# Gates of the later rounds by transfers into 128 partitions, ups on six banks, low parts of the weights on VectorE

## The chip, the cores and the metric

One Trainium2 chip, one of its cores. The metric is the device time of one execution in microseconds (us). PE is TensorE, DVE VectorE, ACT ScalarE, POOL GpSimd, SP SyncE.

## The reference

A small transformer of two blocks over 2 x 512 tokens of width 128. Block 0 has a compressed memory and a mixture of 8 experts, block 1 a cross attention and a mixture of 160 experts. The change touches only the last part, this mixture over all 1024 tokens:

```python
logits = x @ router_w.T + expert_bias[None, :]
probs = jax.nn.sigmoid(logits)
top_w, top_idx = jax.lax.top_k(probs, TOP_K)          # 8 of 160
top_w = top_w / (sum(top_w) + 1e-09) * ROUTED_SCALE
combine = zeros((T, 160)).at[arange(T)[:, None], top_idx].set(top_w)
h1 = jax.nn.silu(jnp.einsum('th,eih->eti', x, w_gate))    # 64 wide per expert
h1w = h1 * combine.T[:, :, None]
routed = jnp.einsum('eti,ehi->th', h1w, w_down)
```

plus a shared expert. Every expert is computed for every token; the gate is zero where it was not chosen.

## The kernel before, in words

The mixture runs in 20 rounds of eight experts, that is four pairs. A pair's two experts, 64 wide each, fill the 128 partitions. A round has four units: two pairs for one half of the tokens (512 columns), the other two pairs, and the same for the other half. A unit has two ups (`up1`, one PSUM bank each), two silus on ACT (`silu1`, L873), one multiplication by the gates on DVE (`weigh1`, L1261, over 1024 columns), the high part on ACT (`high1`, L879), the low part on DVE (`low1`, L1265), and two downs on PE (`down1`), which add up in banks 6 and 7 over all rounds. Every product is three matmuls (L1305 to L1307): high by high, high by low, low by high, in fp32r.

PE's order is written out by hand: 14 ups ahead (`LEAD1` = 7 units), then 40 steps k of four ups (three in the steps of `CATCH_UP`: 2 to 9, 33, 34) alternating with the four downs of units 2k-2 and 2k-1. ACT's and DVE's orders follow the same steps; on DVE a step is `weigh1` of two units, then `low1` of both. A unit's gates must stand in all 64 partitions of each expert. They come in two ways:

- In rounds 0, 4, 8, 12 and 16 (`r % KT == 0`) PE makes them from `combT1`, which holds the gates of 40 experts in three bf16 parts, with a matrix of ones and zeros, `sel1` (`gates1`, L1666, four matmuls of 30 rows for each half of the tokens), into banks 2 to 5, and `weigh1` reads them in PSUM. Around such a step the ups keep to banks 0 and 1 (`gate_steps`).
- In the other rounds SP reads them from `gate_dram`, to which the 120 rows of `gate_rows` were stored once (L505), with two transfers for each half of the tokens: one into partitions 0 to 63, one into 64 to 127 (`spread_gates`, L495), each [64, 4, 512] with the source repeated over the 64 partitions. Three slots (`turned`, `more_room`, half of `gate1`), used in turn; a slot waits for the units that read it.

The weights of a round are one load of 0.5 MB into one of two `raw` buffers (`load_weights`, L481). Up to round 4 POOL splits them (`split1`, L555 and L558). From round 5 on (`SCALAR_FROM`) ACT makes the high parts (`high_ups`, L888; `high_downs`, L897) and POOL subtracts (`low_weights1`, L588 and L591). `up1` waits for `l1_up_split`, `down1` for `l1_down_split`, and SP's next load into that `raw` for `l1_down_split`. SP issues in program order: for each round the spread of one half, the weights of four rounds ahead, the spread of the other half.

`place_ups` is a planner in the program: it gives each up the bank that was used longest ago among those allowed in its step, the earlier up whose silu it waits for, and, in the banks of gates, for which units' `weigh1` it waits.

## Time and profile before

| | us |
|---|---|
| median of three runs | 415.8 |
| the runs | 415.63, 415.80, 419.34 |
| profiled execution, its own time | 417.55 |
| profiled execution, span | 415.8 |
| granted clock of PE, share of full speed | 0.996 |

The span goes from the first instruction to the last; an execution's own time has what lies around it as well. The page has busy times by engine, slices of the span, queues, the chain that ended last, groups of instructions and transfers. A timeline row has the start, the duration, engine, line, operation, output and inputs, and in brackets how long the engine had been idle and who released it. The start of the next row shows that instructions on one engine overlap a little. The mixture of 160 experts begins with the first `weigh1` at 181.62 us.

### The profile page before, as it was taken

What the parts mean: (1) busy time and instruction counts of PE and PEld (TensorE: products, weight loads), DVE (VectorE), ACT (ScalarE), POOL (GpSimd) and SP (SyncE); (2) the same over time, 40 slices, a digit from 0 to 9 for tenths busy, and PEclk for the clock granted to TensorE, in tenths of its full rate; (3) what the DMA queues carried; (4) which work ended last, traced back from release to release, by engine and by line L of the source; (5) the groups of instructions that cost most, each with busy time, mean ns of one, the idle gap of its engine ahead of it and who ended that gap; (6) DMA issues with size and microseconds to landing.
All of it is one profiled execution on the core that took longest, in us unless ns stands there. A gap on an engine that the chain in (4) does not pass through costs nothing.

```text
span 415.8 us, 5445 instructions
## 1 busy us (share of the span) xinstructions
PE 387.0 (93%) x1740; PEld 284.8 (68%) x1740; DVE 350.5 (84%) x482; ACT 271.2 (65%) x418; POOL 134.1 (32%) x126
## 2 busy tenths in 40 slices
PE   0799999999799899999998999999999999999996
PEld 0687767676564346577876777778887788778884
DVE  2878878877895647887999999989999899999996
ACT  1652545554356664887866767788877787786772
POOL 3144456632012595341131133324322143320000
PEclk9989999999999999999999999999999999999999
DMA  6401111112012023029996698569896789981821
GB/s 186 155 2 38 38 41 38 38 57 101 1 25 52 2 102 103 0 79 218 220 223 169 150 226 210 129 151 196 195 203 161 167 196 225 210 166 51 188 66 51
DMA packets 26300, 50.20 MB, mean 121 GB/s; under 512 B 2447, under 2 KB 6567, under 8 KB 26271
## 3 DMA queue, kind: packets, MB, share of 16 engines
q1 hardware_dynamic: 24759, 47.99, 49.3%
q10 hardware_dynamic: 1512, 1.86, 1.5%
q8 instruction: 14, 0.23, 0.3%
q14 instruction: 15, 0.12, 0.1%
HBM read 48.04 MB, written 1.02 MB: 118 GB/s over the span
## 4 chain that ended last, share of the span: by engine, by line
PE 51%; DVE 20%; issue 15%; ACT 10%; ACTq 1%; DMA 1%; DVEq 0%; POOL 0%; POOLq 0%
PE psum L1305 14%; PE psum L1307 12%; PE psum L1306 12%; DVE hw L1261 5%; DVE values_room L1261 4%; DVE stacks L1265 3%; ACT par_hi L879 3%; ACT stacks L879 2%; PE psum L1508 2%; PE psum L1475 2%; PE psum L1315 2%; PE psum L1548 1%; DVE xn L951 1%; DVE stacks L1039 1%; DVE stats L939 1%
## 5 line engine op out<-in xcount | busy, mean ns | idle before, releaser
L1305 PE MATMUL psum<-xT_hi,w_hi 128*128 128x512 f32 x224 | 92.8, 414 | 2.0 <-ACT conv_x L873 1.3
L1307 PE MATMUL psum<-xT_hi,w_lo 128*128 128x512 f32 x224 | 89.3, 399 | 0.0
L1306 PE MATMUL psum<-xT_lo,w_hi 128*128 128x512 f32 x224 | 88.8, 396 | 0.0
L1265 DVE TENSOR_TENSOR stacks<-hw,stacks 128x1024 fp32r<-128x1024 f32 x40 | 58.4, 1460 | 5.2 <-ACT stacks L879 4.8
L588 POOL TENSOR_TENSOR w_lo<-raw,w_hi 128x512 fp32r<-128x512 f32 x15 | 25.4, 1697 | 112.0 <-ACT w_hi L888 112.0
L879 ACT ACTIVATE stacks<-hw 128x1024 fp32r<-128x1024 f32 x40 | 42.4, 1059 | 24.1 <-DVE hw L1261 24.1
L1305 PEld LDWEIGHTS psum<-xT_hi,w_hi 128*128 128x128 f32 x224 | 42.4, 189 | 20.6 <-issue 5.9
L1307 PEld LDWEIGHTS psum<-xT_hi,w_lo 128*128 128x128 f32 x224 | 42.4, 189 | 10.0
L1306 PEld LDWEIGHTS psum<-xT_lo,w_hi 128*128 128x128 f32 x224 | 42.7, 190 | 8.3
L1305 PE MATMUL psum<-stacks,h_all 128*128 128x512 f32 x96 | 38.3, 399 | 2.6 <-DVE stacks L1265 2.6
L1307 PE MATMUL psum<-stacks,h_all 128*128 128x512 f32 x96 | 37.8, 393 | 0.0
L1306 PE MATMUL psum<-stacks,h_all 128*128 128x512 f32 x96 | 37.7, 393 | 0.0
L555 POOL TENSOR_TENSOR w_hi<-raw,const 128x512 fp32r<-128x512 f32 (+1 forms) x21 | 22.9, 1091 | 43.7 <-DMA raw<-w_in 11.3
L591 POOL TENSOR_TENSOR h_all<-raw,h_all 128x512 fp32r<-128x512 f32 x12 | 22.9, 1908 | 20.3 <-ACT h_all L897 20.3
L1265 DVE TENSOR_TENSOR par_lo<-values_room,par_hi 128x1024 fp32r<-128x1024 f32 x20 | 24.5, 1225 | 3.9 <-ACT par_hi L879 3.9
L1265 DVE TENSOR_TENSOR stacks<-values_room,stacks 128x1024 fp32r<-128x1024 f32 x20 | 26.5, 1323 | 1.2 <-ACT stacks L879 1.2
L873 ACT ACTIVATE silu_more<-psum 128x512 f32<-128x512 f32 x40 | 23.4, 593 | 5.7 <-PE psum L1307 5.6
L879 ACT ACTIVATE stacks<-values_room 128x1024 fp32r<-128x1024 f32 x20 | 21.2, 1059 | 5.1 <-DVE values_room L1261 5.0
L1305 PEld LDWEIGHTS psum<-stacks,h_all 128*128 128x128 f32 x96 | 18.0, 188 | 9.4 <-issue 5.3
L558 POOL TENSOR_TENSOR w_lo<-raw,w_hi 128x512 fp32r<-128x512 f32 (+1 forms) x21 | 23.5, 1118 | 1.6
L813 ACT ACTIVATE gate<-psum 77x512 f32<-77x512 f32 x32 | 17.0, 591 | 6.9 <-PE psum L1548 6.7
L879 ACT ACTIVATE par_hi<-values_room 128x1024 fp32r<-128x1024 f32 x20 | 21.1, 1054 | 0.1
(269 smaller groups left out, 832.8 us busy)
## 6 DMA issues: line engine op xcount, KB each, us to landing
raw<-w_in SPq DMA_DIRECT2D x20, 512.0 KB, 4.5
turned<-gate_dram SPq DMA_DIRECT2D x20, 512.0 KB, 7.7
more_room<-gate_dram SPq DMA_DIRECT2D x20, 512.0 KB, 9.6
gate<-gate_dram SPq DMA_DIRECT2D x20, 512.0 KB, 11.4
raw<-w_in SPq DMA_DIRECT2D x8, 384.0 KB, 3.1
par<-split_in ACTq DMA_DIRECT2D x1, 528.0 KB, 8.6
resid<-x SPq DMA_DIRECT2D x1, 512.0 KB, 4.0
gate_dram<-gate_rows SPq DMA_DIRECT2D x1, 480.0 KB, 3.3
```

The source lines that it names most:

```text
L555: pool.tensor_tensor(high, full, const[:, ONES:ONES + 1].broadcast_to([P, width]), ALU.mult)\
L558: pool.tensor_tensor(low, full, high.bitcast(F32), ALU.subtract).then_inc(done, 1)
L588: pool.tensor_tensor(up_lo[r % NUP], raw[r % 2][:, 0:HALF], up_hi[r % NUP].bitcast(F32), ALU.subtract)\
L591: pool.tensor_tensor(down_lo[r % NDOWN], raw[r % 2][:, HALF:2 * HALF], down_hi[r % NDOWN].bitcast(F32), ALU.subtract).then_inc(l1_down_spl ...
L813: act.activation(exps[:, i % NE, :], bank[head_bank(i)][0:C, :], ACT.Exp, scale=SCALE).then_inc(exp_done, 1)
L873: act.activation(silus[w % NSILU][:, i * HALF:(i + 1) * HALF], bank[up_place[h][0]], ACT.Silu).then_inc(l1_silu, 1)
L879: act.activation(h1_hi[w % NH1], weighed[w % NHW], ACT.Copy).then_inc(l1_hi, 1)
L1261: dve.tensor_tensor(by_part(weighed[w % NHW]), by_part(silus[w % NSILU]), gates, ALU.mult).then_inc(l1_hw, 1)
L1265: dve.tensor_tensor(h1_lo[w % NH1], weighed[w % NHW], h1_hi[w % NH1].bitcast(F32), ALU.subtract)\
L1305: mm(dst, wh, rh, start=start, stop=False)
L1306: mm(dst, wh, rl, start=False, stop=False)
L1307: return mm(dst, wl, rh, start=False, stop=stop)
```

## The change

It does four things. (1) All rounds from 1 on read their gates from the slots. The source has another order, so that four groups' rows lie behind each other (8 KB), and one transfer for each half of the tokens fills all 128 partitions of a slot, from a source [2, 64, 2048] whose middle dimension repeats. (2) `gates1` is left for round 0 only. The 40 experts of `combT1` are made rows again by two matmuls (`gate_block`, step k=3), copied by ACT to `gate_rows` (step k=4) and stored by SP ahead of the spreads of round 4. (3) The ups use four banks up to k=4 and all six afterwards. (4) The low parts of the weights from round 5 on are made by DVE behind `low1`, in `low_ups` and `low_downs`; POOL does nothing behind round 4. The experts' order is changed to fit on the host side (`by_place`).

```diff
+BLOCK_AT = 3
...
-        sel1 = sb("sels1", [P, SELS, P], BF16)
+        sel1 = sb("sels1", [P, P + BLOCK], BF16)
...
-        def period_gates(w):
-
-            r, half, _ = pairs_of(w)
-            return r // KT * 2 + half + 1
-
         def spread_index(r, half):
 
-            return (r - r // KT - 1) * 2 + half
+            return (r - 1) * 2 + half
 
         def spread_units(n):
 
-            r, half = n // 2 + n // (2 * (KT - 1)) + 1, n % 2
+            r, half = n // 2 + 1, n % 2
             return PER1 * r + 2 * half + 2
 
         def ups_before(k):
@@ -395,9 +393,9 @@
             before = 2 * LEAD1 + sum(3 if i in CATCH_UP else 4 for i in range(k))
             return min(before, 2 * UNITS1)
 
-        def gate_steps(k):
-
-            return any(k in (2 * r - 1, 2 * r, 2 * r + 1) for r in range(KT, ROUNDS1, KT))
+        def up_banks(k):
+
+            return (0, 1) if k < 1 else (0, 1, 4, 5) if k <= BLOCK_AT + 1 else range(6)
 
         def place_ups():
 
@@ -406,19 +404,10 @@
             for h in range(2 * UNITS1):
                 while h >= ups_before(k + 1):
                     k += 1
-                if h < len(LEAD_BANKS):
-                    at = LEAD_BANKS[h]
-                else:
-                    at = min((0, 1) if k < 1 or gate_steps(k) else range(6), key=lambda b: last_up[b])
-                r = (k - 2) // (2 * KT) * KT
-                gated = at > 1 and k >= 1 and (last_up[at] < ups_before(2 * r - 1) if r > 0 else last_up[at] < 2 * LEAD1)
-                table.append((at, last_up[at], PER1 * (max(r, 0) + 1) if gated else 0))
+                at = LEAD_BANKS[h] if h < len(LEAD_BANKS) else min(up_banks(k), key=lambda b: last_up[b])
+                table.append((at, last_up[at], k >= 1 and at > 1 and last_up[at] < 2 * LEAD1))
                 last_up[at] = h
             return table
-
-        def last_on_gate_banks(h):
-
-            return max(n for n in range(h) if up_place[n][0] > 1)
 
         def pairs_of(w):
 
@@ -489,27 +478,31 @@
                     sp.wait_ge(parts1_ready, len(GATE_SETS))
                 elif n == 1:
                     sp.wait_ge(combT1_psum, 1)
-                rows_of = gate_dram.rearrange("(k g q i) t -> k q i g t", k=KT - 1, g=ROW_GROUPS, i=2)
-                for i in range(2):
-                    src = rows_of[r % KT - 1, r // KT, i, :, half * HALF:(half + 1) * HALF]
-                    sp.dma_start(spread[slot][i * INTER:(i + 1) * INTER, :].rearrange("p (g t) -> p g t", g=ROW_GROUPS),
-                                 src.unsqueeze(0).broadcast_to([INTER, ROW_GROUPS, HALF])).then_inc(l1_spread[slot], 16)
-
-            sp.dma_start(sel1[:, :, :].rearrange("p q c -> p (q c)"), sel1_in.bitcast(BF16)).then_inc(l1_sel_loaded, 16)
+                rows_of = gate_dram.rearrange("h (k q i g) t -> h k q i (g t)", k=KT, i=2, g=ROW_GROUPS)
+                src = rows_of[half, (r - 1) % KT, r // KT, :, :]
+                sp.dma_start(spread[slot][:, :], src.unsqueeze(1).broadcast_to([2, INTER, ROW_GROUPS * HALF])).then_inc(l1_spread[slot], 16)
+
+            sp.dma_start(sel1[:, :], sel1_in.bitcast(BF16)).then_inc(l1_sel_loaded, 16)
             for r in range(2):
                 load_weights(r)
             stack_queries1()
             for r in range(2, NUP + 2):
                 load_weights(r)
             sp.wait_ge(gate_rows_ready, 2)
-            sp.dma_start(gate_dram, gate_rows[:, :]).then_inc(gate_rows_stored, 16)
-            sp.wait_ge(gate_rows_stored, 16)
+            for half in range(2):
+                sp.dma_start(gate_dram[half, 0:KE, :], gate_rows[:, half * HALF:(half + 1) * HALF]).then_inc(gate_rows_stored, 16)
+            sp.wait_ge(gate_rows_stored, 32)
             for half in range(2):
                 spread_gates(1, half)
             for r in range(2, ROUNDS1):
+                if r == KT:
+                    sp.wait_ge(block_rows_ready, 1)
+                    for half in range(2):
+                        sp.dma_start(gate_dram[half, KE:E1, :], gate_rows[0:BLOCK, half * HALF:(half + 1) * HALF])\
+                            .then_inc(gate_rows_stored, 16)
+                    sp.wait_ge(gate_rows_stored, 64)
                 for half in range(2):
-                    if r % KT > 0:
-                        spread_gates(r, half)
+                    spread_gates(r, half)
                     if half == 0 and r + NUP < ROUNDS1:
                         load_weights(r + NUP)
             for i, (t0, t1) in enumerate(((0, NT // 2), (NT // 2, NT // 2 + 2), (NT // 2 + 2, NT))):
@@ -581,15 +574,6 @@
                     pool.wait_ge(l1_down, PER1 * (r - NDOWN + 1))
                 split_part(down_hi[r % NDOWN], down_lo[r % NDOWN], raw[r % 2][:, HALF:2 * HALF], HALF, l1_down_split,
                            2 * r)
-
-            def low_weights1(r):
-
-                pool.wait_ge(l1_up_hi, r - SCALAR_FROM + 1)
-                pool.tensor_tensor(up_lo[r % NUP], raw[r % 2][:, 0:HALF], up_hi[r % NUP].bitcast(F32), ALU.subtract)\
-                    .then_inc(l1_up_split, 2)
-                pool.wait_ge(l1_down_hi, r - SCALAR_FROM + 1)
-                pool.tensor_tensor(down_lo[r % NDOWN], raw[r % 2][:, HALF:2 * HALF], down_hi[r % NDOWN].bitcast(F32),
-                                   ALU.subtract).then_inc(l1_down_split, 2)
 
             def keys_low():
 
@@ -685,8 +669,8 @@
                 split1(r)
             rows_low()
             gate_rests()
-            for r in range(NUP, ROUNDS1):
-                (low_weights1 if r >= SCALAR_FROM else split1)(r)
+            for r in range(NUP, SCALAR_FROM):
+                split1(r)
 
 
         @block.scalar
@@ -916,6 +900,11 @@
                         high1(i)
                     if i < 2 and k > 1:
                         high1(2 * k + i)
+                if k == BLOCK_AT + 1:
+                    act.wait_ge(block_psum, 1)
+                    act.wait_ge(gate_rows_stored, 32)
+                    act.activation(gate_rows[0:BLOCK, :].rearrange("p (h t) -> p h t", h=2), psum[0:BLOCK, 2:4, :], ACT.Copy)\
+                        .then_inc(block_rows_ready, 1)
                 for i in range(ups_before(k), ups_before(k + 1)):
                     high_ups(i)
                 for i in range(2):
@@ -1248,12 +1237,12 @@
             def weigh1(w):
                 dve.wait_ge(l1_silu, 2 * w + 2)
                 r, half, pair = pairs_of(w)
-                if r % KT == 0:
-                    dve.wait_ge(l1_gates, period_gates(w))
+                if r == 0:
+                    dve.wait_ge(l1_gates, half + 1)
                     gates = psum[:, 2 + pair:4 + pair, :]
                 else:
                     n = spread_index(r, half)
-                    dve.wait_ge(l1_spread[n % NSPREAD], 32 * (n // NSPREAD + 1))
+                    dve.wait_ge(l1_spread[n % NSPREAD], 16 * (n // NSPREAD + 1))
                     gates = by_part(spread[n % NSPREAD][:, pair * HALF:(pair + 2) * HALF])
                 if w >= NHW:
                     dve.wait_ge(l1_hi, w + 1 - NHW)
@@ -1264,6 +1253,25 @@
                 dve.wait_ge(l1_hi, w + 1)
                 dve.tensor_tensor(h1_lo[w % NH1], weighed[w % NHW], h1_hi[w % NH1].bitcast(F32), ALU.subtract)\
                     .then_inc(l1_lo, 1)
+
+            def low_ups(k):
+                for h in range(ups_before(k), ups_before(k + 1)):
+                    r, i = divmod(h + 1 - HIGH_UPS_LATER, 2 * PER1)
+                    r += NUP - 1
+                    if i == 0 and SCALAR_FROM <= r < ROUNDS1:
+                        dve.wait_ge(l1_up_hi, r - SCALAR_FROM + 1)
+                        dve.wait_ge(l1_up_split, 2 * r)
+                        dve.tensor_tensor(up_lo[r % NUP], raw[r % 2][:, 0:HALF], up_hi[r % NUP].bitcast(F32), ALU.subtract)\
+                            .then_inc(l1_up_split, 2)
+
+            def low_downs(k):
+                r, i = divmod(2 * k - 2, PER1)
+                r += NDOWN - 1
+                if i == 0 and SCALAR_FROM <= r < ROUNDS1:
+                    dve.wait_ge(l1_down_hi, r - SCALAR_FROM + 1)
+                    dve.wait_ge(l1_down_split, 2 * r)
+                    dve.tensor_tensor(down_lo[r % NDOWN], raw[r % 2][:, HALF:2 * HALF], down_hi[r % NDOWN].bitcast(F32),
+                                      ALU.subtract).then_inc(l1_down_split, 2)
 
             for w in range(0, UNITS1, 2):
                 weigh1(w)
@@ -1272,6 +1280,9 @@
                 if w == 0:
                     add_shared()
                 low1(w + 1)
+                if w > 0:
+                    low_ups(w // 2 - 1)
+                    low_downs(w // 2 - 1)
                 if SUMS_AT <= w < SUMS_AT + NT:
                     sum_gates(w - SUMS_AT)
                     sum_gates(w - SUMS_AT + 1)
@@ -1638,14 +1649,16 @@
                 r, half, pair = pairs_of(w)
                 if w % PER1 == 0 and i == 0:
                     pe.wait_ge(l1_up_split, 2 * (r + 1))
-                at, prior, weighed_units = up_place[h]
+                at, prior, gates_gone = up_place[h]
                 if prior >= 0:
                     pe.wait_ge(l1_silu, prior + 1)
                 elif at in (2, 3):
                     pe.wait_ge(prob_ready, len(GATE_SETS))
                     pe.wait_ge(keys_ready, at - 1)
-                if weighed_units:
-                    pe.wait_ge(l1_hw, weighed_units)
+                if gates_gone:
+                    pe.wait_ge(l1_hw, PER1)
+                    if at < 4:
+                        pe.wait_ge(block_rows_ready, 1)
                 c = slice((pair + i) * P, (pair + i + 1) * P)
                 three(bank[at], (up_hi[r % NUP][:, c], up_lo[r % NUP][:, c]), cols(half), True, True).then_inc(l1_up, 1)
 
@@ -1657,14 +1670,19 @@
                     pe.wait_ge(combT1_dve, 1)
                     pe.wait_ge(combT1_act, 1)
                 else:
-                    pe.wait_ge(l1_hw, w if half == 1 else w - PER1 * (KT - 1))
-                    if w >= PER1 and half == 0:
-                        pe.wait_ge(l1_silu, last_on_gate_banks(ups_before(w // 2)) + 1)
+                    pe.wait_ge(l1_hw, w)
                 c = slice(half * HALF, (half + 1) * HALF)
                 for g in range(ROW_GROUPS):
                     k = slice(g * CELL, g * CELL + 3 * EC)
-                    last = mm(bank[2 + g], sel1[k, r // KT, :], combT1[k, c], start=True, stop=True)
+                    last = mm(bank[2 + g], sel1[k, 0:P], combT1[k, c], start=True, stop=True)
                 last.then_inc(l1_gates, 1)
+
+            def gate_block():
+                pe.wait_ge(l1_hw, PER1)
+                for half in range(2):
+                    last = mm(bank[2 + half][0:BLOCK, :], sel1[:, P:P + BLOCK], combT1[:, half * HALF:(half + 1) * HALF],
+                              start=True, stop=True)
+                last.then_inc(block_psum, 1)
 
             def down1(h):
                 w, i = divmod(h, 2)
@@ -1698,8 +1716,8 @@
                     gates1(2)
                 up1(h)
             for k in range(UNITS1 // 2):
-                if k > 1 and k // 2 % KT == 0:
-                    gates1(2 * k)
+                if k == BLOCK_AT:
+                    gate_block()
                 for i in range(4):
                     if ups_before(k) + i < ups_before(k + 1):
                         up1(ups_before(k) + i)
...
+    def by_place(w):
+        blocks = w.reshape((KT, BLOCK) + w.shape[1:])
+        first = blocks[0:1].reshape((1, ROW_GROUPS, EC // 2, 2) + w.shape[1:])
+        rest = blocks[1:KT].reshape((KT - 1, EC // 2, 2, ROW_GROUPS) + w.shape[1:]).transpose(0, 3, 1, 2, 4, 5)
+        return np.concatenate([first, rest], axis=0)
+
+    gate = by_place(arr(L1_ffn_w_gate)).transpose(2, 0, 5, 1, 3, 4).reshape(ROUNDS1, P, ROW_GROUPS * P)
+    down = by_place(arr(L1_ffn_w_down)).transpose(2, 0, 3, 5, 1, 4).reshape(ROUNDS1, P, ROW_GROUPS * P)
...
-    gate_dram = nc.dram_tensor("gate_dram", (KE, B * T), F32, kind="Internal").ap()
+    gate_dram = nc.dram_tensor("gate_dram", (2, E1, HALF), F32, kind="Internal").ap()
```

## Rows read from the trace of the kernel before

**Rows 1.** Page, part 1: busy us (share of the span) xinstructions

```profile
PE 387.0 (93%) x1740; PEld 284.8 (68%) x1740; DVE 350.5 (84%) x482; ACT 271.2 (65%) x418; POOL 134.1 (32%) x126
```

**Rows 2.** Windows: one period of four rounds, then clock, DMA share, GB/s

```profile
core 0: us, PE busy (x) PEld busy (x) DVE busy (x) ACT busy (x) POOL busy (x), PEclk, DMA share, GB/s
...
280.34:326.43 46.09, 46.04 (x201) 35.96 (x202) 43.51 (x33) 36.62 (x56) 15.03 (x8) 1.00 0.83 183
```

**Rows 3.** Timeline of PE: first and last of 60 starts; start, us, engine, line

```profile
331.22 0.39 PE L1305 MATMUL psum<-stacks,h_all 128*128 128x512 f32 x1
...
344.92 0.40 PE L1307 MATMUL psum<-xT_hi,w_lo 128*128 128x512 f32 x1
```

**Rows 4.** Timeline of DVE: unit 8, then steps of units 22 and 24

```profile
205.53 1.22 DVE L1261 TENSOR_TENSOR hw<-silu_out,gate 128x1024 f32<-128x1024 f32 x1
...
245.98 1.22 DVE L1261 TENSOR_TENSOR hw<-silu_more,more_room 128x1024 f32<-128x1024 f32 x1
...
250.89 1.22 DVE L1261 TENSOR_TENSOR hw<-silu_out,gate 128x1024 f32<-128x1024 f32 x1
252.03 2.32 DVE L1261 TENSOR_TENSOR values_room<-gated,gate 128x1024 f32<-128x1024 f32 x1
254.27 2.31 DVE L1265 TENSOR_TENSOR stacks<-hw,stacks 128x1024 fp32r<-128x1024 f32 x1
...
257.64 1.21 DVE L1261 TENSOR_TENSOR hw<-conv_x,turned 128x1024 f32<-128x1024 f32 x1
```

**Rows 5.** Timeline of POOL: the same step

```profile
251.35 1.91 POOL L588 TENSOR_TENSOR w_lo<-raw,w_hi 128x512 fp32r<-128x512 f32 x1 [8.73 <-ACT w_hi L888]
253.22 2.28 POOL L591 TENSOR_TENSOR par_lo<-raw,par_hi 128x512 fp32r<-128x512 f32 x1
```

**Rows 6.** Timeline of DVE: round 12, then a wait in round 13

```profile
320.34 1.22 DVE L1261 TENSOR_TENSOR hw<-silu_out,psum 128x1024 f32<-128x1024 f32 x1
...
326.43 1.22 DVE L1261 TENSOR_TENSOR hw<-conv_x,psum 128x1024 f32<-128x1024 f32 x1 [0.89 <-PE psum L1666]
...
331.41 1.22 DVE L1261 TENSOR_TENSOR hw<-xn,turned 128x1024 f32<-128x1024 f32 x1
...
334.53 1.48 DVE L1265 TENSOR_TENSOR stacks<-hw,stacks 128x1024 fp32r<-128x1024 f32 x1 [0.76 <-ACT stacks L879]
```

**Rows 7.** Timeline of DVE: units 64, 66 and 78

```profile
366.44 1.22 DVE L1261 TENSOR_TENSOR hw<-silu_out,psum 128x1024 f32<-128x1024 f32 x1
...
372.54 1.22 DVE L1261 TENSOR_TENSOR hw<-conv_x,psum 128x1024 f32<-128x1024 f32 x1 [0.41 <-issue]
...
404.25 1.22 DVE L1261 TENSOR_TENSOR hw<-silu_more,gate 128x1024 f32<-128x1024 f32 x1
```

**Rows 8.** Groups of DVE by form, whole span: busy us, mean ns | idle

```profile
L1039 DVE TENSOR_TENSOR stacks<-addend,stacks 128x512 fp32r<-128x512 f32 x2 | 1.3, 688 | 0.1
```

**Rows 9.** Timeline of ACT: step k=3, and the high parts of weights

```profile
201.32 0.60 ACT L873 ACTIVATE xn<-psum 128x512 f32<-128x512 f32 x1 [1.40 <-PE psum L1307]
201.86 1.06 ACT L879 ACTIVATE stacks<-hw 128x1024 fp32r<-128x1024 f32 x1
...
343.06 0.63 ACT L888 ACTIVATE w_hi<-raw 128x512 fp32r<-128x512 f32 x1
```

**Rows 10.** Timeline of PE: a set of gate products

```profile
325.60 0.40 PE L1307 MATMUL psum<-par_hi,h_all 128*128 128x512 f32 x1
325.93 0.40 PE L1666 MATMUL psum<-combT,sels 30*128 30x512 bf16 x4
...
326.82 0.40 PE L1307 MATMUL psum<-xT_hi,w_lo 128*128 128x512 f32 x1
```

**Rows 11.** Windows: a weight load alone; spreads of gates; columns of rows 2

```profile
99.00:100.00 1.00, 1.00 (x5) 0.53 (x5) 1.00 (x1) 0.00 (x0) 0.00 (x0) 1.00 1.02 397
196.00:198.00 2.00, 2.00 (x10) 1.63 (x9) 0.00 (x0) 1.72 (x4) 1.30 (x1) 1.00 1.07 211
```

**Rows 12.** Page, part 6: the store of gates; KB, us to landing

```profile
gate_dram<-gate_rows SPq DMA_DIRECT2D x1, 480.0 KB, 3.3
```

**Rows 13.** Timeline of SP's queue: the first spread of gates

```profile
183.54 1.33 SPq L495 DMA_DIRECT2D turned<-gate_dram  x2
```

More of the change, by code:

```diff
@@ L305, in build_program @@
         gate_rows_stored = sem("gate_rows_stored")
+        block_psum = sem("block_psum")
+        block_rows_ready = sem("block_rows_ready")
         l1_spread = [sem(f"l1_spread{slot}") for slot in range(NSPREAD)]
@@ L1755 @@
                            axis=2)
-    gate = arr(L1_ffn_w_gate).reshape(KT, ROW_GROUPS, EC // 2, 2, INTER, P).transpose(2, 0, 5, 1, 3, 4)\
-        .reshape(ROUNDS1, P, ROW_GROUPS * P)
-    down = arr(L1_ffn_w_down).reshape(KT, ROW_GROUPS, EC // 2, 2, P, INTER).transpose(2, 0, 3, 5, 1, 4)\
-        .reshape(ROUNDS1, P, ROW_GROUPS * P)
+    def by_place(w):
[5 more added lines that the diff above has]
+    down = by_place(arr(L1_ffn_w_down)).transpose(2, 0, 3, 5, 1, 4).reshape(ROUNDS1, P, ROW_GROUPS * P)
     w1_in = np.concatenate([gate, down], axis=2)
@@ L1780 @@
         sel0_in[n, n::E0, :] = one
-    sel1_in = np.zeros((P, SELS, P), np.uint16)
-    for q in range(SELS):
-        for g in range(ROW_GROUPS):
-            for part in range(3):
-                row = g * CELL + part * EC + 2 * q
-                sel1_in[row, q, 0:INTER] = one
-                sel1_in[row + 1, q, INTER:P] = one
-    sel1_in = sel1_in.reshape(P, SELS * P)
+    sel1_in = np.zeros((P, P + BLOCK), np.uint16)
+    for g in range(ROW_GROUPS):
+        for part in range(3):
+            row = g * CELL + part * EC
+            sel1_in[row, 0:INTER] = one
+            sel1_in[row + 1, INTER:P] = one
+            for e in range(EC):
+                sel1_in[row + e, P + e * ROW_GROUPS + g] = one
     arrays = {"x": arr(x), "ctx": ctx, "conv_w": arr(L0_xattn_conv_w), "conv_b": arr(L0_xattn_conv_b),
```

## The prediction

> **What bounds the kernel now.** I read the page first: PE is busy 93% of the span, DVE 84%, ACT 65%, POOL 32% [rows 1]. The change touches only the second mixture of experts (from 181.6 us to the end), so the rest is read there.
>
> The table of windows over four rounds (46.09 us) shows PE busy for 46.04 us and DVE for 43.51 [rows 2]. Neither is plainly the bound, so both are counted by the step (two units: two `weigh1`, two `low1` on DVE; four ups and four downs, 24 matmuls, on PE).
>
> PE: from 331.22 to 344.92 us 60 starts follow each other without a gap [rows 3], 13.70/59 = 0.2322 us each. A step is 24 x 0.2322 = 5.57 us, a round 11.14; a catch-up step (three ups) 21 x 0.2322 = 4.88.
>
> DVE: an undisturbed step runs from the `weigh1` at 245.98 to that at 250.89, 4.92 us with its 0.20 us wait for ACT. The next runs from 250.89 to 257.64, 6.75 us, because two instructions take 2.32 and 2.31 us where their neighbours take 1.22 [rows 4]; POOL's two subtractions stand exactly beside them, at 251.35 and 253.22 us [rows 5]. So a usual round is 4.92 + 6.75 = 11.67 us, 1.83 of it beside POOL. In a round whose gates come from PSUM, DVE is hardly slowed (one operand is in PSUM) but waits 0.89 us for the gate products: 320.34 to 331.41, 11.07 us [rows 6]. Three usual rounds and one of these make 46.1 us, which is also PE's time for four rounds: 44.6 of ups and downs and about 1.5 for two sets of gate products with the waits around them. From the unit at 205.53 (number 8) to that at 366.44 (number 64), 14 rounds, the trace has 160.9 us [rows 4, 7].
>
> **The change part by part, against the profiled span of 415.8 us.**
>
> *1. Contention removed.* POOL does nothing after round 4. Usual rounds lose 1.83 us on DVE.
>
> *2. The subtractions come to DVE.* The same form, 128x512 fp32r from SBUF, took 688 ns on DVE [rows 8]. The 128x1024 one takes 1.23 and its successor starts 1.14 after it [rows 4], so I take 0.65 each, bounds 0.60 and 0.69. By the placement rules `low_ups` and `low_downs` give one at unit 4, 27 behind units 8 to 62 (both of a round in one step from round 8 on) and two behind unit 64. They wait for ACT's high part of the step before, long done; queued behind them are the next `weigh1`, and so ACT's `high1` and PE's downs.
>
> DVE from unit 8 to 64: 28 x 4.92 + 27 x 0.65 = 155.3 us. ACT may add up to 0.2 a round, since its two high parts of weights (0.63 each) stand ahead of the next `high1` [rows 9]: up to 158.1.
>
> *3. Gate products of rounds 4, 8, 12, 16 go.* With a set among them, the starts from 325.60 to 326.82 take 1.22 us where the three ordinary intervals alone would take 0.70, so a set costs 0.52 [rows 10]; eight sets, 4.2 us of PE. DVE's waits for them go too. The ups no longer have only two banks in three steps of each period; what that costs is inside the 1.5 us above. What is late next is PE's own floor: from unit 18 on, 23 steps x 5.57 = 128.1 against DVE's 23 x 4.92 + 22 x 0.65 = 127.5. Ahead of it (units 8 to 18) PE has catch-up steps and DVE is the bound, 5 x 4.92 + 5 x 0.65 = 27.9. The stretch becomes 128.1 + 27.9 = 156.0 us, 4.9 less than now (bounds: 7.7 less if the two engines did not meet and DVE ran at 0.60 without ACT's delay, 2.8 less at 158.1).
>
> *4. The new gate block.* Two full matmuls, 0.46 us, and an instruction of ACT over 1024 elements a partition, as `high1` 1.06 us [rows 9]. In that step (k=3, from 201.3 us) ACT had been waiting 1.40 us for PE, and the `high1` behind it began at 201.86 [rows 9]: its unit, one step of 4.92 ahead of the 205.53 of unit 8, began at 200.61 and ended at 201.83, so a later PE is felt: +0.6. The first DVE subtraction falls in the same place (its 0.65 lies beside it). ACT's copy has ACT's slack as cover; without it 1.06. The first ups may use four banks, not six, until then. Together +0.7, bounds 0 and 2.
>
> *5. The end.* From unit 66 on DVE is busy without a break up to its last units [rows 7] and its work there is unchanged: 0. The step at unit 64 gets two subtractions (+1.3) and loses its wait of 0.41: today it takes 6.10, from 366.44 to 372.54 [rows 7], of which 4.92 is the usual step and 0.7 the sums of gates and a lengthened subtraction; afterwards 4.92 + some 0.5 + 1.3 = 6.7, so +0.6.
>
> *6. SP and the transfers.* Rounds 4, 8, 12, 16 now need spreads: 38 transfers of 1.049 MB and, inside the stage, 14 loads of 0.524 MB, 47.2 MB, or 2.62 MB a round. In 11.14 us that asks for 235 GB/s. Today's spreads, each into 64 partitions, fill the engines at 211 GB/s (share 1.07); a weight load into 128 partitions, alone, ran at 397 GB/s at a share of 1.02 [rows 11]. The spread's new shape is in no row; its rate lies between 211 and 397. I take the upper end, as the target is what the weight load has, and 1.049 MB then takes 2.7 us, hidden in the 11 us between the freeing of a slot and its use. SP also waits for the block's rows to be stored, 3.3 us like today's store [rows 12], once, some ten units ahead of their use: free.
>
> The Trainium skill, page "SBUF — State Buffer", section "Door 1: The DMA port swizzle", says that partitions 0 to 63 reach eight of the sixteen ports, with an asymptote of about 218 GB/s, and all 128 reach 436. The rows at 211 and 397 agree. By this rule the spreads would not bind and the sum stands; by the other reading, rival C, it would be near 418.7.
>
> Sum: -4.9 + 0.7 + 0.6 = -3.6: span 412.2, which I give as 412.0. The profiled execution's own time is 417.55 us, 1.75 above its span; so some 413.8 for such an execution. The median of the runs, 415.8, is 1.75 below that own time, and the forecast for a median is 412.0 us.
>
> **The rivals.**
>
> *A. PE's floor is reached everywhere.* DVE's subtraction costs 0.60 or less and ACT hides. For it: PE's 93%. Against: the catch-up steps. PE's work from unit 8 to 64 is 5 x 4.88 + 23 x 5.57 = 152.5 us, 3.5 less than in the sum: 408.5 us, and 408 if the later PE of part 4 is made up as well.
>
> *B. DVE keeps what POOL gives back.* ACT's high parts ahead of `high1` delay each round by 0.3, or the two tied engines stall each other: rounds of 11.4: 14 x 11.4 = 159.6, 1.3 less than today, and +1.3 for parts 4 and 5: 415.8, no change. For it: a DVE wait of 0.76 us on ACT at 334.5 us [rows 6]. Against: PE was the bound there.
>
> *C. The source sets the rate of the spreads.* All partitions read the same few rows of DRAM, so the transfers stay at 211 GB/s. First spread at 183.5 [rows 13]; 47.2 MB at that rate take 223.7 us; last landing at 407.2 if no slot is ever late; its first `weigh1` starts today at 404.25 [rows 7], 11.5 us ahead of the end: 418.7, or a little more or less, as stretches above the rate are seen and slots fill late: 417 to 422. It decides as soon as the rate is below 235 GB/s. Against: 211 is 0.53 of 397, close to the half that half of the partitions would give [rows 11], so I give it little.
>
> *D. The transfer does not run on all engines: the slower side.* The source's outermost dimension is now 2 (the pair), where every spread of today has 64. If the split over the sixteen engines goes by it, two engines carry a spread. 397/16 = 24.8 GB/s each [rows 11], 49.6 for two: 21.1 us a spread, 38 of them 803 us, from 183.5 to 987, and 11.5 behind: about 1000 us. It decides as soon as a spread takes over 5.6 us, that is on seven engines or fewer. For it: nothing in the trace excludes it, as no large transfer there has a small outer dimension. Against: also no row shows a transfer so narrowed, and by its destination, 128 partitions like the weight load's, it would use all. With no row on either side it is the largest single risk, but I hold the destination for the likelier guide.
>
> The Trainium skill, page "DMA: Bandwidth & Descriptors", section "Why a DMA increments its semaphore by 16 and not by 1", speaks for D: the number of engines is the largest one up to 16 that divides the slowest dimension of both sides, here 2 and 128, so 2. That gives the 1000 us above; the trace has no row to weigh it by.
>
> **Chances.** Forecast 0.54 (its own range 409.5 to 414.5), A 0.09, B 0.13, C 0.08, D 0.16. The range 408 to 420.5 holds the first four nearly whole and leaves out D, which no useful range can take in. About 1% (4.2 us: under 411.6, over 420.0) is what a measurement tells from no change. Faster: 0.30 of the forecast's 0.54 and A, 0.39. Slower: D, and 0.02 of C, 0.18. Same: 0.43.
>
> **What would show it.** Right: no DVE instruction of 2.3 us behind round 4; subtractions of about 0.69 us on DVE; every round from unit 18 on at 11.1 to 11.3 us; 1 MB spreads landing in some 5 us; unit 8 about 0.7 us later; PE starts of downs without gaps from unit 18. Wrong: DVE waiting for the transfers (C, D: look at the landing times, and whether the share of the engines stays low while DVE waits); a DVE step with the subtractions over 6.3 us (B); rounds under 11.1 us.

## The result, and the profile after

The changed kernel takes 992.7 us (median of 4 runs, 991.9 to 994.1) against 416.9 us for the kernel before beside it (4 runs, 415.6 to 419.3): 2.38 times as long, interval 2.367 to 2.393. The profiled execution has an own time of 994.1 us and a span of 992.3. That is the time of rival D, priced at about 1000 us with a chance of 0.16; the forecast was 412.0.

Parts 1 and 2 of the page of the changed kernel, then the first line of part 4 and a line of part 6:

```profile
span 992.3 us, 5354 instructions
PE 468.1 (47%) x1710; PEld 339.9 (34%) x1710; DVE 349.8 (35%) x512; ACT 268.5 (27%) x419; POOL 80.3 (8%) x96
...
PEclk9999999975667666666766666766667666676666
DMA  4111012111111111111111112112121111111111
...
DMA 40%; SPq 18%; PE 12%; issue 11%; another core or an unknown queue 9%; DVE 6%; ACT 3%; ACTq 0%; POOL 0%; DVEq 0%; POOLq 0%
...
raw<-w_in SPq DMA_DIRECT2D x20, 512.0 KB, 36.7
```

No compute engine is busy for half of the span, where PE stood at 93% [rows 1], and yet the DMA row shows one or two tenths. Read the two together: a kernel that waits for transfers while most of the sixteen DMA engines have nothing to do. The chain says the same, with its largest part DMA. Weight loads, which landed 4.5 us after their issue before, now take 36.7 us; they stand in one queue with the spreads.

The queue of SP and the multiplications by the gates on DVE, at the start of the stage (the bracket is the wait ahead of an instruction):

```profile
182.87 0.61 SPq L483 DMA_DIRECT2D turned<-gate_dram  x1
183.52 0.52 SPq L483 DMA_DIRECT2D more_room<-gate_dram  x1
184.09 16.95 SPq L483 DMA_DIRECT2D gate<-gate_dram  x1
201.08 19.53 SPq L470 DMA_DIRECT2D raw<-w_in  x1
220.65 2.83 SPq L483 DMA_DIRECT2D turned<-gate_dram  x1
```

```profile
205.45 1.23 DVE L1250 TENSOR_TENSOR hw<-xn,turned 128x1024 f32<-128x1024 f32 x1 [12.46 <-DMA turned<-gate_dram]
...
226.29 1.23 DVE L1250 TENSOR_TENSOR hw<-silu_more,more_room 128x1024 f32<-128x1024 f32 x1 [15.23 <-issue]
...
246.22 1.23 DVE L1250 TENSOR_TENSOR hw<-silu_out,gate 128x1024 f32<-128x1024 f32 x1 [14.93 <-DMA gate<-gate_dram]
...
978.86 1.23 DVE L1250 TENSOR_TENSOR hw<-silu_more,more_room 128x1024 f32<-128x1024 f32 x1 [14.91 <-DMA more_room<-gate_dram]
```

The first spread is issued at 182.87 and DVE uses it at 205.45; the next two follow 20.8 and 19.9 us apart, and the 38th is used at 978.86: (978.86 - 205.45)/37 = 20.9 us a spread. A `dma_start` itself takes 16.95 and 19.53 us on the queue, where it took 0.5 to 0.6: I read that as a queue without room, though no view shows how much it holds. The subtractions on DVE and the two-operand instructions have the durations forecast (0.68 to 0.69 us, 1.22 to 1.23), so the extra time is not in them.

The longest waits from 180 to 990 us (total, times, longest) name who passes the wait on:

```profile
ACT stacks L863 <- DVE hw L1250: 608.2, 37, 20.7
PE psum L1316 <- DVE stacks L1254: 483.1, 37, 17.5
DVE hw L1250 <- issue: 313.0, 20, 19.0
DVE hw L1250 <- DMA more_room<-gate_dram: 89.4, 6, 14.9
```

ACT's 608 us is the largest number and tells least: it waits for DVE, which waits for gates once for each spread, in half of the cases under the name "issue", where no landing was tied to the instruction; by their spacing they are the same waits.

The granted clock falls too. After PE's first long wait, 7.66 us for DVE, it is 0.50 from 209.17 to 215.00 us, the lower level of 1.2 GHz, and matmuls start 0.43 us apart in place of 0.23. The digits 5 to 7 in PEclk are slices that hold both levels. While PE waits for transfers anyway this can hardly show; behind the last multiplication it does: with a clock of 0.55 from 983 to 987 us, DVE waits 2.82 us for PE there, where it waited 1.13 us before.

### The profile page after: what moved, and what is told of

It is laid out like the page before. It is cut to its first block, busy times and chain, and to the rows that moved or that the text cites. A ratio compares the mean times of both kernels' runs of the same rounds, so it can differ in the third digit from the quotient of the medians.

```text
span 992.3 us, 5354 instructions
## 1 busy us (share of the span) xinstructions
PE 468.1 (47%) x1710; PEld 339.9 (34%) x1710; DVE 349.8 (35%) x512; ACT 268.5 (27%) x419; POOL 80.3 (8%) x96
## 4 chain that ended last, share of the span: by engine, by line
DMA 40%; SPq 18%; PE 12%; issue 11%; another core or an unknown queue 9%; DVE 6%; ACT 3%; ACTq 0%; POOL 0%; DVEq 0%; POOLq 0%
DMA turned<-gate_dram 15%; SPq L470 14%; DMA gate<-gate_dram 12%; DMA more_room<-gate_dram 9%; DMA gate_dram<-gate_rows 3%; PE psum L1316 3%; PE psum L1318 2%; PE psum L1317 2%; SPq L483 2%; SPq L501 2%; DVE hw L1250 1%; PE psum L1519 1%; PE psum L1486 1%; DVE h_all L1273 1%
## 5 line engine op out<-in xcount | busy, mean ns | idle before, releaser
L1316 PE MATMUL psum<-stacks,h_all 128*128 128x512 f32 x96 | 56.3, 587 | 368.9 <-DVE stacks L1254 368.9
L1316 PEld LDWEIGHTS psum<-stacks,h_all 128*128 128x128 f32 x96 | 26.3, 274 | 386.1 <-DVE stacks L1254 208.4
L1316 PE MATMUL psum<-xT_hi,w_hi 128*128 128x512 f32 x224 | 106.0, 473 | 17.4 <-ACT gate_rows L906 16.0
L1317 PE MATMUL psum<-xT_lo,w_hi 128*128 128x512 f32 x224 | 101.4, 453 | 0.0
L1318 PE MATMUL psum<-xT_hi,w_lo 128*128 128x512 f32 x224 | 100.5, 449 | 0.0
L1316 PE MATMUL psum<-stacks,par_hi 128*128 128x512 f32 x24 | 14.7, 611 | 114.2 <-DVE stacks L1254 114.2
L1316 PEld LDWEIGHTS psum<-xT_hi,w_hi 128*128 128x128 f32 x224 | 51.5, 230 | 37.7 <-ACT silu_more L857 17.1
L1317 PEld LDWEIGHTS psum<-xT_lo,w_hi 128*128 128x128 f32 x224 | 51.1, 228 | 11.8
L1318 PEld LDWEIGHTS psum<-xT_hi,w_lo 128*128 128x128 f32 x224 | 50.3, 224 | 13.3
L1317 PE MATMUL psum<-stacks,h_all 128*128 128x512 f32 x96 | 51.1, 532 | 0.0
L1318 PE MATMUL psum<-stacks,h_all 128*128 128x512 f32 x96 | 50.1, 522 | 0.0
L1254 DVE TENSOR_TENSOR stacks<-hw,stacks 128x1024 fp32r<-128x1024 f32 x40 | 49.0, 1225 | 2.5 <-ACT stacks L863 2.5
L1318 PEld LDWEIGHTS psum<-stacks,h_all 128*128 128x128 f32 x96 | 26.2, 272 | 7.3
L1317 PEld LDWEIGHTS psum<-stacks,h_all 128*128 128x128 f32 x96 | 26.9, 280 | 4.8
## 6 DMA issues: line engine op xcount, KB each, us to landing
raw<-w_in SPq DMA_DIRECT2D x20, 512.0 KB, 36.7
```

Of the source, the lines that this page charges most:

```text
L1254: dve.tensor_tensor(h1_lo[w % NH1], weighed[w % NHW], h1_hi[w % NH1].bitcast(F32), ALU.subtract)\
L1316: mm(dst, wh, rh, start=start, stop=False)
L1317: mm(dst, wh, rl, start=False, stop=False)
L1318: return mm(dst, wl, rh, start=False, stop=stop)
```

## The experiments

"Spread" below means the transfer of the gates of one half and one round, 1.049 MB, into all 128 partitions. The kernel before took 416.6, 416.6 and 416.3 us beside the first three groups of runs (17, 15 and 17 runs), and 416.0 in one run beside the last. Two theories at first: D, the source's outer dimension of 2 puts each spread on two engines; against it, that something else in the change (the source rows, the contention, a wait) is late.

### Where the two engines come from

**e1_halves** undoes the new shape only: two transfers of 64 partitions for each spread, everything else of the change kept. DVE's wait goes from 16 to 32 for a spread, which is left out here.

```diff
-                src = rows_of[half, (r - 1) % KT, r // KT, :, :]
-                sp.dma_start(spread[slot][:, :], src.unsqueeze(1).broadcast_to([2, INTER, ROW_GROUPS * HALF])).then_inc(l1_spread[slot], 16)
+                for i in range(2):
+                    src = rows_of[half, (r - 1) % KT, r // KT, i, :]
+                    sp.dma_start(spread[slot][i * INTER:(i + 1) * INTER, :],
+                                 src.unsqueeze(0).broadcast_to([INTER, ROW_GROUPS * HALF])).then_inc(l1_spread[slot], 16)
```

> The changed kernel with each spread sent as two transfers of 64 partitions again (source repeated 64 times as its outermost dimension, 8 KB rows), everything else of the change kept. Theory N (the source's outermost dimension of 2 leaves two engines to a spread): the spreads go back to about 211 GB/s, the kernel comes back to 412 to 422 us, near 418 if that rate is the bound (2.62 MB a round need 235 GB/s). Rival S (8 KB rows, or one source row read 64 times, are slow whatever the split): it stays over 600 us. Rival P (something else in the change, such as DVE's new work, holds the rounds back): over 430 us.

**e2_woven64** keeps one transfer but turns its order: the two experts of a pair lie in neighbouring partitions (2m and 2m+1), so that the source is [64 (repeated), 2, 2048] and its outer dimension 64. The host writes the gate and down weights in that order, and the ones of `sel1` follow (both left out here); `WOVEN` is 64.

```diff
-                sp.dma_start(spread[slot][:, :], src.unsqueeze(1).broadcast_to([2, INTER, ROW_GROUPS * HALF])).then_inc(l1_spread[slot], 16)
+                sp.dma_start(spread[slot][:, :],
+                             src.unsqueeze(0).broadcast_to([WOVEN, 2, ROW_GROUPS * HALF])).then_inc(l1_spread[slot], 16)
```

> The changed kernel with one transfer of 128 partitions for each spread, but with the two experts of a pair woven (partition 2m and 2m+1 in place of 0 to 63 and 64 to 127), so that the source's outermost dimension is 64 (repeated) and the pair comes second; the host's order of the weights and the ones of sel1 follow. Bytes, rows of 8 KB and target are those of the change. Theory N: all sixteen engines carry it, a spread alone runs near the 397 GB/s of a weight load, it lands in about 5 us, and the kernel takes about 412 us (409.5 to 414.5), the forecast of the sum. Rival S: near 990 us as before. Rival C (the source of few rows sets the rate at about 211 GB/s even over 128 partitions): 417 to 422 us.

**e3_outer4**, **e5_outer8** and **e9_outer16** make the outer dimension 4, 8 and 16 (`src.unsqueeze(1).broadcast_to([SPLIT_BY, P // SPLIT_BY, ROW_GROUPS * HALF])`, as many different rows of gates, each in 32, 16 or 8 neighbouring partitions, so most gates are those of other experts).

> The changed kernel with a source of four different rows of 8 KB, each repeated 32 times, in place of two repeated 64 times (so most gates are those of other experts; all the rest of the work is the same). Theory N: four engines, each with 1.049/4 MB for a spread and 0.524/16 MB for a load, 0.557 MB a round at 24.8 GB/s = 22.5 us a round; 19 rounds from 183 us and 11.5 us behind: about 622 us. Rival S: no change, near 990 us.

> The changed kernel with a source of eight different rows of 8 KB, each repeated 16 times (most gates are those of other experts; all the rest of the work is the same). Theory N: eight engines, each with 1.049/8 MB twice and 0.524/16 MB once in a round, 0.295 MB at 24.8 GB/s = 11.9 us a round, 19 of them from 183 us and 11.5 behind: about 421 us, so just over the 5.6 us for a spread at which the transfers become the bound. Rival (time falls with the outer dimension without a floor by engines, for instance by the number of different rows read): between 300 and 631 us scaled as rows, which would be at or under 412 only if no floor is left.

> The changed kernel with a source of sixteen different rows of 8 KB, each repeated 8 times (most gates are those of other experts; all the rest of the work is the same). Theory N: sixteen engines, each with eight partitions as in a weight load: the transfers no longer bind and the kernel takes what the woven one took, 409 to 411 us. Rival (what slowed eight engines to 19 GB/s each, where two and four ran at 23 to 24, is the number of engines on neighbouring partitions or the rows read, and goes on growing): over 415 us.

Measured: e1 424.4 us (ratio 1.019, 1.014 to 1.024), e2 409.7 (0.986, 0.982 to 0.991), e3 631.3, e5 496.5 and e9 418.5 (one run each). e2 is 1.4% faster than the kernel before, clear of noise, and inside its 409.5 to 414.5; e1 is 2.4 us above its 412 to 422. Below are the windows from 300 to 380 us; the last three columns are granted clock, DMA share, GB/s. The changed kernel:

```profile
300.00:380.00 80.00, 22.35 (x67) 16.87 (x67) 19.24 (x18) 14.51 (x22) 0.00 (x0) 0.65 0.16 61
```

e3, outer dimension 4:

```profile
300.00:380.00 80.00, 52.49 (x170) 39.45 (x168) 39.50 (x37) 30.75 (x48) 0.00 (x0) 0.81 0.33 120
```

e5, outer dimension 8:

```profile
300.00:380.00 80.00, 64.44 (x248) 49.53 (x249) 55.88 (x52) 47.34 (x75) 0.00 (x0) 0.94 0.56 171
```

e9, outer dimension 16:

```profile
300.00:380.00 80.00, 79.18 (x341) 63.41 (x340) 76.33 (x80) 62.12 (x97) 0.00 (x0) 1.00 1.00 233
```

e1, two halves:

```profile
300.00:380.00 80.00, 75.11 (x316) 58.97 (x317) 71.19 (x67) 60.39 (x96) 0.00 (x0) 1.00 1.02 220
```

e2, woven:

```profile
300.00:380.00 80.00, 79.63 (x344) 63.94 (x343) 76.92 (x83) 63.33 (x98) 0.00 (x0) 1.00 0.61 231
```

The share times 16 is the mean number of engines at work: 2.6, 5.3, 9.0 and 16.0 for outer dimensions of 2, 4, 8 and 16 (the weight loads, on all engines, are in it). GB/s divided by that number is what one busy engine moves: 23.8, 22.7, 19.1, 14.6, then 13.5 for the halves and 23.7 for the woven pair. So D holds: undoing the shape alone takes away 568 us, and the number of engines follows the outer dimension. From the `weigh1` of unit 4 (202.43 us) to that of unit 76 (605.66) e3's 18 rounds took 22.4 us each, against 22.5 expected; its total is 9 us above the 622 expected.

The Trainium skill, page "DMA: Bandwidth & Descriptors", section "Why a DMA increments its semaphore by 16 and not by 1", says that a transfer goes to the largest number of engines up to 16 that divides the slowest dimension of both sides. The shares of 0.16 and 0.33 agree.

But e5 and e9 missed: 496.5 us instead of 421, and 418.5 instead of 409 to 411. The engines that they should use do work, and each moves less. e9's landing time in part 6, then e2's:

```profile
turned<-gate_dram SPq DMA_DIRECT2D x13, 1024.0 KB, 11.4
```

```profile
turned<-gate_dram SPq DMA_DIRECT2D x13, 1024.0 KB, 6.3
```

**e11_rows64** and **e12_rows32** ask whether it is the number of different rows read or the number of neighbouring partitions that get one row: from round 4 on 64 rows in 2 partitions each, and 32 rows in 4 each (`src.unsqueeze(1).broadcast_to([ROWS, P // ROWS, ROW_GROUPS * HALF])`).

> The changed kernel with, from round 4 on, a source of 64 different rows of 8 KB, each for two neighbouring partitions, and in rounds 1 to 3 the woven source (so most gates are those of other experts; the rest of the work is the same). Sixteen rows for eight partitions each ran at 233 GB/s on all sixteen engines, the woven source at about 400. Theory T (what counts is which partitions an engine may take: with 64 or 32 pieces of the outermost dimension an engine can be given groups apart from each other, with 16 pieces only eight neighbours): about 400 GB/s while a spread runs, 409 to 412 us. Rival R (what counts is how many different rows are read, two being fast and sixteen slow): 233 GB/s or less, over 416 us.

> The same with 32 different rows, each for four neighbouring partitions. Theory T: as with 64, 409 to 412 us, if four neighbours can still be handed out apart. Rival R: over 416 us. If 64 is fast and 32 slow, the size of the neighbourhood that one piece fixes decides.

Measured 410.8 and 412.2 us (one run each, before 416.0 in that group; e12 is 0.2 us above its range). The windows of e11 and e12:

```profile
300.00:380.00 80.00, 79.65 (x344) 63.97 (x343) 77.14 (x83) 63.07 (x97) 0.00 (x0) 1.00 0.62 230
```

```profile
300.00:380.00 80.00, 79.64 (x343) 63.95 (x342) 77.11 (x83) 61.69 (x95) 0.00 (x0) 1.00 0.63 230
```

At 23.2 and 22.8 GB/s an engine, both are as quick as the woven pair, which reads two rows. So reading many rows does not slow the transfers (the two runs read the same rows in every round, e9 changing ones; that was not tested apart). What goes with the rate, once all engines run, is how many neighbouring partitions one outer step covers: 2 or 4 give about 23 GB/s an engine, 8 give 14.6, and 16 (on eight engines) 19.1. Large pieces alone do not slow an engine: 64 and 32 neighbours on two and four engines gave 23.8 and 22.7. And the 19.1 of e5 is a mean of quick and slow stretches with the same eight engines at work:

```profile
321.00:322.00 1.00, 0.32 (x2) 0.00 (x0) 1.00 (x2) 1.00 (x3) 0.00 (x0) 1.00 0.51 213
332.00:333.00 1.00, 1.00 (x6) 0.80 (x5) 0.02 (x1) 0.00 (x0) 0.00 (x0) 1.00 0.49 106
```

That points to engines that get in each other's way where they write into SBUF, but no run shows which engine writes which partition; that cause is argued, not shown. The Trainium skill's "DMA: Bandwidth & Descriptors", section "The descriptor swizzle", has each engine of a 128-partition transfer write groups of four neighbours of its own port; the edge between pieces of 4 and of 8 agrees with it, but that e3's four engines kept 22.7 GB/s each is not explained by it.

e1's two halves are the 211 GB/s of [rows 11] again (220, share 1.02). With 2.62 MB a round that is 11.9 us, above PE's 11.1, and e1's rounds from unit 28 to 76 take 11.8: the transfers are the bound, and the change without its new transfer is 8 us slower than before, near the 417 to 422 that rival C had priced for another cause.

### The rest of the sum

**e4_dve_low_alone** makes the subtractions on DVE in the kernel before, gates and banks as they were. **e6_pool_low** is e2 with the subtractions back on POOL. **e7_two_banks** is e2 with the ups on banks 0 and 1 in the three steps around rounds 4, 8, 12 and 16.

> The kernel before with one part of the change alone: the low parts of the weights from round 5 on by DVE, POOL idle there; gates, banks and transfers as before. The sum says: usual rounds lose 1.83 us of lengthened DVE instructions and gain 2 x 0.65 us; PE still has its gate products (44.6 + 1.5 = 46.1 us for four rounds), so where PE is the bound nothing is won: 414 to 416 us, 0.2 to 0.4% under the kernel before. If contention alone had been the bound: 5.4 us less over 14 rounds, 410 us. If the subtractions cost DVE more than POOL took from it: over 417 us.

> The woven kernel (one spread of 128 partitions on all engines) with the low parts of the weights given back to POOL: gates and banks of the change without its third part. Theory: now all 19 rounds read their gates from SBUF and stand beside POOL, so each DVE round costs 4.92 + 6.75 = 11.67 us; from unit 8 to unit 64 163.4 us in place of the woven kernel's 154.2, the whole 418 to 419 us, slower than the kernel before. The third part alone gave nothing, so the gain of the two together is no sum of gains. Rival (PE's gate products were the bound and DVE had room): 410 to 412 us.

The rule that e7 adds in `up_banks`:

```diff
+            if any(k in (2 * r - 1, 2 * r, 2 * r + 1) for r in range(KT, ROUNDS1, KT)):
+                return (0, 1)
             return (0, 1) if k < 1 else (0, 1, 4, 5) if k <= BLOCK_AT + 1 else range(6)
```

> The woven kernel with the ups kept to banks 0 and 1 again in the three steps around rounds 4, 8, 12 and 16, as in the kernel before, though no gate product needs the others. Theory: the bank rule alone costs PE some waits of 0.2 to 0.7 us in each of the four places, which DVE, the bound, mostly covers: 409.5 to 411 us against 409.7. Rival (six banks throughout carry much of the gain): over 412 us.

Measured: e4 416.9 us (ratio 1.001, 0.998 to 1.004), e6 419.6 (1.008, 1.005 to 1.010), e7 410.5 (0.985, 0.982 to 0.989). e4 is 0.9 us above its 414 to 416 and e6 0.6 us above its 418 to 419; e7 is as expected. The windows from unit 8 to unit 64 of e4, e6 and e2, columns as in [rows 2]:

```profile
206.35:367.34 160.99, 156.76 (x681) 121.53 (x680) 149.02 (x141) 122.97 (x189) 0.00 (x0) 1.00 0.86 187
```

```profile
204.26:367.49 163.23, 156.04 (x658) 122.14 (x658) 159.96 (x114) 124.27 (x190) 53.08 (x27) 1.00 0.61 222
```

```profile
204.41:358.56 154.15, 153.31 (x658) 123.10 (x658) 148.39 (x141) 123.06 (x190) 0.00 (x0) 1.00 0.64 237
```

This is the two-bound picture of [rows 2] taken apart. With DVE relieved alone (e4) its busy time falls from 154.1 to 149.0, yet the stretch stays at 161.0 (160.9 before): PE still makes the gate products of rounds 4, 8, 12 and 16, is busy for 156.8 us and waits 3.4 us for ACT's silus beside three of them (at 271, 317 and 365 us). With PE relieved alone (e6) DVE has all its rounds at 11.67 us instead of three in four, and the stretch is 163.2, as 14 x 11.67 says. Only both together give 154.2. The bank rule alone is worth at most 0.8 us, within the intervals of e2 and e7.

e6 also shows the contention at its usual place. DVE, then POOL:

```profile
309.11 1.22 DVE L1261 TENSOR_TENSOR hw<-xn,gate 128x1024 f32<-128x1024 f32 x1
310.25 2.32 DVE L1261 TENSOR_TENSOR values_room<-par,gate 128x1024 f32<-128x1024 f32 x1
```

```profile
309.57 1.92 POOL L583 TENSOR_TENSOR w_lo<-raw,w_hi 128x512 fp32r<-128x512 f32 x1 [7.51 <-ACT w_hi L883]
311.45 2.27 POOL L586 TENSOR_TENSOR par_lo<-raw,par_hi 128x512 fp32r<-128x512 f32 x1
```

### Two tries to go further

**e8_sums_early** (e2 with `SUMS_AT` at 0 instead of 64) moves the sums of gates off the last part. **e10_in_the_gap** (e2 with the subtractions and the sums between the two `low1` of a step, where DVE waits 0.20 us for ACT, `low_downs` one step later, and the sums spread from unit 62 on) fills that wait.

> The woven kernel with the sums of the gates (eight instructions, 0.49 us a step, and the three small ones of the scale) moved from units 64 to 72 to units 0 to 8, where DVE waits 1.0 and 2.3 us for ACT. If DVE is the bound from unit 8 to the end, 4 x 0.49 + 0.65 = 2.6 us leave its line and the waits hide most of them: 407 to 408 us against 409.7. If PE's own floor is reached there, 409 to 410.

> The woven kernel with DVE's new subtractions and the sums of the gates put between the two low1 of a step, where DVE waits 0.20 us for ACT, one subtraction of weights a step and one sum a step (units 62 to 76), not both behind low1. If the wait hides 0.2 us of each, DVE needs some 27 x 0.2 + 8 x 0.2 = 7 us less and PE's floor (48 x 0.2321 = 11.14 us a round, and its 4 us of waits between 205 and 400 us) becomes the bound from unit 16 on: 406 to 408 us against 409.7. Rival (PE's downs of the second unit come later by a subtraction, and PE, already nearly at its floor, waits for them): 409.5 to 411.

Measured: e8 410.1 us (0.985, 0.981 to 0.989) and e10 412.0 (median of eleven runs, a twelfth took 416.9; 0.990, 0.987 to 0.993). Both missed their forecasts, and e10 its rival's 409.5 to 411 as well. In e8 the part behind unit 64 takes 47.8 us instead of e2's 49.8, but units 0 to 8 take 26.0 instead of 24.6, and the stretch between them 154.8 instead of 154.2: from unit 0 to the end 228.5 against 228.6. The waits did not take the sums in: of DVE's two waits for ACT the one of 1.01 us fell to 0.51, but the one of 2.25 stayed at 2.26: ACT's `high1` stands there behind silus that wait for PE, and these began later as well (2.6 us later than in e2, with the stage itself 2.2 us later). The other 0.6 us are the three small instructions of the scale, behind unit 8. So the work moved to a place where DVE was the bound as well. In e10 the wait is filled, and in the execution with a trace (414.6 us; the eleven go from 410.4 to 414.7) the price stands on another queue. SP of e10, the multiplication that waits, then SP of e2:

```profile
307.12 0.34 SPq L471 DMA_DIRECT2D raw<-w_in  x1
307.50 0.51 SPq L484 DMA_DIRECT2D turned<-gate_dram  x1
308.06 0.60 SPq L484 DMA_DIRECT2D more_room<-gate_dram  x1
...
316.03 1.23 DVE L1252 TENSOR_TENSOR hw<-silu_more,turned 128x1024 f32<-128x1024 f32 x1 [2.56 <-issue]
```

```profile
309.53 0.33 SPq L471 DMA_DIRECT2D raw<-w_in  x1
309.91 0.51 SPq L484 DMA_DIRECT2D gate<-gate_dram  x1
311.80 0.51 SPq L484 DMA_DIRECT2D turned<-gate_dram  x1
```

The weight load waits until `low_downs` has freed its buffer (306.40 + 0.68, issue 307.12). In e10 that comes later in the order, both spreads are already due behind it, and all three go out within a microsecond; in e2 the second spread is issued 1.9 us after the first, when its own slot comes free. The gates in `turned` are used 8.5 us after their issue and DVE waits 2.6 us, and there are five such waits, 7.0 us, between 200 and 400 us. That the close issues cause them is argued from this one trace.

## Why the prediction was wrong

*Part 6, the rate of the spread: this step failed.* It set the unknown shape between 211 and 397 GB/s and chose the upper end because the target has 128 partitions like the weight load's. Both ends were rows of transfers on all sixteen engines, so the bracket could not hold a transfer on two. The source's outer dimension decided: two engines, share 0.16, 61 GB/s. Rival D had the mechanism and the price by its terms: 21.1 us a spread, measured 20.9; 803 us for 38, measured 978.86 - 182.87 = 796.0; 11.5 us behind the last, measured 992.3 - 978.86 = 13.4. (The end is longer by the waits for PE at the lower clock.) Its threshold, seven engines or fewer, left out the weight loads and took 24.8 GB/s for every engine: e5, on eight, took 496.5 us. What was wrong in the forecast was the choice, not the arithmetic: for a shape that no row shows, the rule that the prediction quotes under rival D and the 128 partitions of the target pointed to different numbers of engines, and the rule's got 0.16.

*The rest of the sum* can be read in e2, which differs from the changed kernel only in the order within the pair. Parts 1 to 3: units 8 to 64 take 154.2 us, 6.8 less than before; forecast 4.9 less. The bound of 7.7 less does not come out of the prediction's own terms: 28 x 4.92 + 27 x 0.60 = 154.0, which is 6.9 less, and that is nearly what was measured. DVE's instruction was mis-sized: a subtraction costs 0.60 us from start to start, as here, not 0.65, and ACT's high parts cost nothing beside it.

```profile
308.22 0.68 DVE L1266 TENSOR_TENSOR w_lo<-raw,w_hi 128x512 fp32r<-128x512 f32 x1
308.82 0.68 DVE L1275 TENSOR_TENSOR par_lo<-raw,par_hi 128x512 fp32r<-128x512 f32 x1
309.42 1.22 DVE L1252 TENSOR_TENSOR hw<-silu_more,turned 128x1024 f32<-128x1024 f32 x1
```

Nor did PE's floor of 11.14 us a round bind before the end: from unit 20 (236.97) to unit 60 (347.50) the rounds take 11.05 us, DVE's 2 x 4.92 + 2 x 0.60 = 11.04. PE is busy for all of these 110.5 us and, at 11.14 us for a round's work, falls behind by some 0.09 us a round (an estimate from these figures); the ups run seven units ahead, so it can do that for a while. The sum had treated the slower of the two as the bound from unit 18 on, and the prediction had listed rounds under 11.1 us as a sign of being wrong. In e7, where PE is busy for 78.9 of the 80 us from 236 to 316, the rounds go from 11.05 to 11.14 at about 316 us, and there the floor shows.

Part 4: units 0 to 8 take 24.6 us against 23.9, +0.7 as forecast. Part 5: from unit 64 to the end 49.8 against 49.4, +0.5 (forecast +0.6). The stage began 1.8 us earlier (179.8 against 181.6), which is no gain of the change: e7, the same up to there, began at 181.8. -6.8 + 0.7 + 0.5 - 1.8 = -7.4, and 415.8 - 7.4 = 408.4, e2's span.

*Rival A*, 408.5 with PE's floor everywhere, is near e2's span but for another reason: DVE sets the rounds. *Rival B* fell: a DVE step with both subtractions, 303.29 to 309.42, takes 6.13 us, under the 6.3 that would have spoken for it. *Rival C* fell as the prediction put it: the same two rows of DRAM, read by all partitions, run at up to 434 GB/s (e2, the window of the 250th microsecond, share 1.08, with two spreads under way and no load):

```profile
249.00:250.00 1.00, 1.00 (x6) 0.82 (x5) 1.00 (x2) 1.00 (x2) 0.00 (x0) 1.00 1.08 434
```

## What to carry to other kernels

Before a transfer takes a new shape, read its source and its target from the outermost dimension inwards: a small one on the source's side left most engines without work here, and a row for the same bytes in another shape is no bound for it. Put the repeated dimension outermost and let one step of it cover at most four neighbouring partitions; here that turned 992.7 us into 409.7. And where two engines share the bound, an experiment with one of them relieved showed nothing or a loss here, so a part of a change that measures zero alone may still be needed for all of the gain: the subtractions on DVE changed nothing in e4, and without them e2's 409.7 us become e6's 419.6.

## What the runs showed that was not expected

- All sixteen engines busy is not yet their full rate. Over the 80 us, spreads in pieces of eight partitions moved 233 GB/s at a share of 1.00 and two halves 220 GB/s at 1.02; the woven ones moved 231 at 0.61, which is 379 GB/s for a full share. The share says that engines are at work, and GB/s over the share says how well.
- The price of a slow transfer falls on the whole queue: weight loads of 0.5 MB landed 36.7, 17.2, 11.0 and 6.3 us after their issue with outer dimensions of 2, 4, 8 and 16, and 3.7 us in e2.
- The 128x512 subtraction has a duration of 0.68 us and a successor 0.60 us later, as the 128x1024 one has 1.22 and 1.14: the spacing, not the duration, is the term for a sum.
